# A fused attention and FP4 feed-forward layer: earlier rstd chain, split projections for the last two chunks, another order of work

## The diff under test

The rstd of the second span of tiles (4 to 7) is taken from ScalarE's square root, as the first already is, and VectorE does the statistics and steps of both before the maxima of the second and third weights; it normalises tiles 0 to 3 itself, where ScalarE had two of them. The projections of the last two chunks (numbers 2 and 3) become three fp32r products each; ScalarE writes the high parts, GpSimd the low parts of xn and of the three weights. The low parts of k and q of chunks 0 and 1, and of the gate and up weights, move from GpSimd to VectorE. Tile 15 gets x added on GpSimd ahead of its down product, which VectorE adds last, and down(15) becomes TensorE's last product. Chunk 1 is projected earlier and the feed-forward tiles start later in the list, and the lists of all engines and the order of the banks follow. Each engine waits for all output tiles before it reads the flag that decides on a slow second pass.

```diff
-    highs = [("kT", 0), ("wgT", 0), ("wuT", 0), ("kT", 1), ("qT", 1), ("kT", 2), ("qT", 2), ("qT", 3), ("kT", 3)]
-    lows = []
-    pool_lows = [("k", 0), ("k", 1), ("q", 1), ("k", 2), ("q", 2), ("q", 3), ("k", 3)]
+    highs = [("kT", 0), ("kT", 1), ("qT", 1), ("wgT", 0), ("wuT", 0), ("kT", 2), ("kT", 3), ("qT", 2), ("qT", 3)]
+    lows = [("k", 0), ("q", 1), ("k", 1)]
+    pool_lows = [("k", 2), ("k", 3), ("q", 2), ("q", 3)]
     xq_lows = [c for c in range(chunks) if (c + 1) * PER_CHUNK > split_ffn_from]
 
...
-    pool_outs = [0, 1, 2, 3, 4, 5, 6, 7, 8, 11, 13, 12, 10, 14, 15, 9]
+    pool_outs = [0, 2, 1, 3, 4, 5, 6, 7, 8, 11, 12, 10, 13, 9, 14]
     dve_outs = []
-    out_order = [0, 1, 2, 3, 4, 5, 6, 7, 8, 11, 13, 12, 10, 14, 15, 9]
+    fused_outs = [15]
+    split_qkv = [2, 3]
+    attn_highs = ['qT', 'kT', 'vT']
+    attn_lows = ['qT', 'kT', 'vT']
+    out_order = [0, 2, 1, 3, 4, 5, 6, 7, 8, 11, 12, 10, 13, 9, 14, 15]
...
-    root_spans = [0]
+    root_spans = [0, 1]
...
-    act_norms = [2, 3, 4, 5, 6, 7, 8, 9, 10, 11, 12, 13, 14, 15]
-    dve_norms = [0, 1]
+    act_norms = [4, 5, 6, 7, 8, 9, 10, 11, 12, 13, 14, 15]
+    dve_norms = [0, 1, 2, 3]
...
+            if pool_outs:
+                engine.wait_ge(out_done, len(pool_outs))
+            if dve_outs:
+                engine.wait_ge(dve_out_done, len(dve_outs))
+            if fused_outs:
+                engine.wait_ge(fused_out_done, len(fused_outs))
...
+            def add_x(t):
+                pool.wait_ge(bank_copied, copy_place[("z", order.index(t))] + 1)
+                pool.tensor_tensor(z_sb[:, t, :], z_sb[:, t, :], x_sb[:, t, :], ALU.add).then_inc(x_added, 1)
...
+            def low_attn(kind):
+                n, w = ("qT", "kT", "vT").index(kind), {"qT": wq_sb, "kT": wk_sb, "vT": wv_sb}[kind]
+                pool.wait_ge(attn_high_done, attn_highs.index(kind) + 1)
+                pool.tensor_tensor(attn_low[:, n, :], w[:, :], attn_high[:, n, :].bitcast(F32),
+                                   ALU.subtract).then_inc(attn_low_done, 1)
+
+            def low_xn(c):
+                pool.wait_ge(bank_copied, copy_place[("xnT", c)] + 1)
+                pool.tensor_tensor(xn_low[:, c % 2, :], xn_T[:, c % 2, :], xn_high[:, c % 2, :].bitcast(F32),
+                                   ALU.subtract).then_inc(xn_low_done, 1)
...
-                    empty(("xnT", c), xn_T[:, c % 2, :])
+                    if c >= 2:
+                        act.wait_ge(bank_filled, max(place[(k, c - 2)] for k in ("qT", "kT", "vT")) + 1)
+                    empty(("xnT", c), xn_T[:, c % 2, :], high=xn_high[:, c % 2, :] if c in split_qkv else None)
...
+                    if c >= 1:
+                        act.wait_ge(bank_filled, place[("vo", c - 1)] + 1)
...
+            def high_attn(kind):
+                n, w = ("qT", "kT", "vT").index(kind), {"qT": wq_sb, "kT": wk_sb, "vT": wv_sb}[kind]
+                act.wait_ge(attn_weights_loaded[kind], 16)
+                act.activation(attn_high[:, n, :], w[:, :], ACT.Copy).then_inc(attn_high_done, 1)
...
+            def add_down(j):
+                n = place[("down", j)]
+                dve.wait_ge(bank_filled, n + 1)
+                dve.wait_ge(x_added, fused_outs.index(j) + 1)
+                dve.tensor_tensor(z_sb[:, j, :], shared[n % 3][:, :d], z_sb[:, j, :], ALU.add).then_inc(fused_out_done, 1)
...
+            def low_weights(n, key):
+                dve.wait_ge(high_done, highs.index((key, 0)) + 1)
+                dve.tensor_tensor(w_low[:, n, :], w_T[:, n, :], w_high[:, n, :].bitcast(F32),
+                                  ALU.subtract).then_inc(w_low_done, 1)
...
-            tile_stats(0); tile_stats(1); tile_stats(2); tile_stats(3); mean_and_variance(0); tile_stats(4)
-            rstd_step(0, 0); weight_max(0); rstd_step(0, 1); block_scales(w_quant, 0); rstd_step(0, 2)
-            weight_max(1); rstd_step(0, 3); weight_max(2); rstd_step(0, 4); block_scales(w_quant, 1); rstd_finish(0)
-            block_scales(w_quant, 2); layer_norm(0); block_inverse(w_quant, 0); layer_norm(1)
-            block_inverse(w_quant, 1); block_inverse(w_quant, 2); tile_stats(5); tile_stats(6); tile_stats(7)
-            max_x(0); add_magic(w_quant, 0); mean_and_variance(1); take_magic(w_quant, 0); tile_stats(8)
...
+            tile_stats(0); tile_stats(1); tile_stats(2); mean_and_variance(0); tile_stats(3); tile_stats(4)
+            mean_and_variance(1); mean_and_variance(2); mean_and_variance(3); mean_and_variance(4); tile_stats(5)
+            tile_stats(6); tile_stats(7); rstd_step(0, 0); mean_and_variance(5); mean_and_variance(6)
+            mean_and_variance(7); rstd_step(0, 1); rstd_step(1, 0); rstd_step(0, 2); weight_max(0); rstd_step(0, 3)
+            block_scales(w_quant, 0); rstd_step(0, 4); rstd_step(1, 1); rstd_finish(0); rstd_step(1, 2)
+            layer_norm(0); layer_norm(1); rstd_step(1, 3); layer_norm(2); layer_norm(3); rstd_step(1, 4)
+            tile_stats(8); rstd_finish(1); mean_and_variance(8); tile_stats(9); block_inverse(w_quant, 0); max_x(0)
...
+            row_max(15); add_magic(h_quant, 15); add_ffn(12); take_magic(h_quant, 15); invert_sum(15)
+            dequantise(h_quant, 15); add_ffn(13); add_ffn(14); add_down(15); add_ffn(15)
...
-                    pe.matmul(bank((kind, c))[:, :], w[:, :], xn_T[:, c % 2, :], start=True,
-                              stop=True).then_inc(bank_filled, 1)
+                    if c in split_qkv:
+                        n = ("qT", "kT", "vT").index(kind)
+                        after(attn_low_done, attn_lows.index(kind) + 1)
+                        after(xn_low_done, split_qkv.index(c) + 1)
+                        mm = split_product(bank((kind, c))[:, :], w[:, :], attn_high[:, n, :], attn_low[:, n, :],
+                                           xn_T[:, c % 2, :], xn_high[:, c % 2, :], xn_low[:, c % 2, :], True, True)
+                    else:
+                        mm = pe.matmul(bank((kind, c))[:, :], w[:, :], xn_T[:, c % 2, :], start=True, stop=True)
+                    mm.then_inc(bank_filled, 1)
...
-            gram(); fill_qkv("xnT", 0); keep_busy(6); sum_bound(); fill_qkv("kT", 0); fill_qkv("qT", 0)
-            fill_qkv("vT", 0); score(0); fill_weights("wgT", 0); fill_qkv("vo", 0); score(1); turn_p(0, 0)
-            fill_weights("wuT", 1); score(2); turn_p(1, 0); attend(0); fill_weights("wdT", 2); attend(1); score(3)
-            turn_p(2, 0); fill_xq(0); attend(2); turn_p(3, 0); gate_up(0); fill_qkv("xnT", 1); attend(3)
-            fill_qkv("qT", 1); fill_qkv("vT", 1); gate_up(1); fill_qkv("xnT", 2); fill_qkv("kT", 1)
...
-            turn_p(14, 0); score(15); turn_h(14); turn_h(15); attend(14); down(14); turn_p(15, 0); down(15)
-            attend(15)
...
+            gram(); fill_qkv("xnT", 0); keep_busy(6); fill_qkv("qT", 0); fill_qkv("kT", 0); fill_qkv("xnT", 1)
+            sum_bound(); score(0); fill_qkv("vT", 0); fill_qkv("kT", 1); turn_p(0, 0); score(1); fill_qkv("vo", 0)
+            fill_qkv("qT", 1); fill_weights("wgT", 0); turn_p(1, 0); score(2); attend(0); fill_qkv("vT", 1)
+            attend(1); fill_xq(0); score(3); turn_p(2, 0); fill_qkv("vo", 1); fill_weights("wuT", 1); score(4)
+            turn_p(3, 0); attend(2); fill_xq(1); attend(3); score(5); turn_p(4, 0); turn_p(4, 1); gate_up(0)
+            fill_weights("wdT", 2); attend(4); turn_p(5, 1); score(6); turn_p(5, 0); gate_up(1); fill_qkv("xnT", 2)
+            attend(5); turn_p(6, 0); score(7); gate_up(2); turn_p(6, 1); fill_qkv("xnT", 3); fill_qkv("kT", 2)
...
+            turn_h(15); attend(15); down(14); down(15)
...
```

More of the change, by code:

```diff
@@ L81, in layer_kernel @@
     fills = [
[12 rows of a table removed]
[11 rows of a table added]
+        ("down", 13), ("hT", 15), ("z", 15), ("down", 14), ("down", 15),
     ]
@@ L103, in layer_kernel @@
     magics = [
-        ("w", 0), ("w", 1), ("w", 2), ("x", 0), ("x", 1), ("h", 0), ("x", 2), ("h", 1), ("x", 3), ("h", 2),
+        ("w", 0), ("x", 0), ("w", 1), ("x", 1), ("w", 2), ("h", 0), ("h", 1), ("x", 2), ("h", 2), ("x", 3),
         ("h", 3), ("h", 4), ("h", 5), ("h", 6), ("h", 7), ("h", 8), ("h", 9), ("h", 10), ("h", 11), ("h", 12),
@@ L158, in layer_kernel @@
         xq_high, xq_low = sb("xq_high", [P, tiles * P], F32R), sb("xq_low", [P, tiles * P], F32R)
+        if split_qkv:
+            xn_high, xn_low = sb("xn_high", [P, 2, CHUNK], F32R), sb("xn_low", [P, 2, CHUNK], F32R)
+            attn_high, attn_low = sb("attn_high", [P, 3, d], F32R), sb("attn_low", [P, 3, d], F32R)
         q_high, q_low = sb("q_high", [P, tiles * P], F32R), sb("q_low", [P, tiles * P], F32R)
@@ L211, in layer_kernel @@
         high_done = sem("high_done")
+        attn_high_done = sem("attn_high_done")
+        attn_low_done = sem("attn_low_done")
+        xn_low_done = sem("xn_low_done")
         xq_low_done = sem("xq_low_done")
@@ L246, in layer_kernel @@
         dve_out_done = sem("dve_out_done")
+        x_added = sem("x_added")
```

(153 more changed lines are left out.)

25 lines of the change are left out of this document (removed), and 23 rows, old and new, of the table fills.

## What the kernel has to compute

```python
x = L0_attn_x                                   # (2, 1024, 128), float32
xn = _layernorm(x)
# attention: causal, one head of 128, per batch of 1024 rows
q, k, v = relu(xn @ Wq + bq), relu(xn @ Wk + bk), relu(xn @ Wv + bv)
e = einsum('bqd,bkd->bqk', q, k) / sqrt(128) - 10000 * causal
e = exp(e - max(e)); attn = e / sum(e)
a = relu(einsum('bqk,bkd->bqd', attn, v) @ Wo + bo)
# feed-forward: activations and weights go through FP4 in blocks of 16
gate, up = fp4_linear(xn, w_gate), fp4_linear(xn, w_up)   # 352 wide
f = fp4_linear(silu(gate) * up, w_down)
return x + a + f
# fp4_linear(x, w): scale = max(max|block|/6, 1e-12); each value is rounded to
# {0, .5, 1, 1.5, 2, 3, 4, 6} * scale with its sign; then x_q @ w_q.T
```

## The kernel as it stood

| | before |
|---|---|
| median of 3 runs | 110.64 us (110.45 to 110.65) |
| profiled execution | 110.14 us, span 108.3 us |
| TensorE matmul (PE) busy | 97.0 us, 90% |
| VectorE (DVE) busy | 87.6 us, 81% |
| ScalarE (ACT) busy | 79.4 us, 73% |
| GpSimd (POOL) busy | 62.2 us, 57% |
| chain that ended last | PE 86%, ACT 5%, POOL 3%, DVE 1% |

### Its profile

One profiled execution on the slowest core, in us unless ns is written; L12 is line 12 of the kernel. 1 busy time (PEld: TensorE's weight loads), 2 busy tenths in 40 slices (PEclk: granted clock), 3 DMA queues, 4 the chain that ended last, 5 costly groups with the idle time before them and its releaser, 6 DMA issues.

```text
span 108.3 us, 2237 instructions
## 1 busy us (share of the span) xinstructions
PE 97.0 (90%) x682; PEld 84.2 (78%) x682; DVE 87.6 (81%) x291; ACT 79.4 (73%) x188; POOL 62.2 (57%) x94
## 2 busy tenths in 40 slices
PE   0994997966999999999999999999999999999930
PEld 0793464556684998688989998998999999999920
DVE  1399988897999799979899699969999499998310
ACT  0568798799999999889838749757755677866710
POOL 6007879823369998987945729851661507333340
PEclk9999999999999999999999999999999999999998
DMA  1991000000000000000000011000010000000120
GB/s 39 333 284 53 3 0 0 6 0 3 0 0 0 0 0 24 6 0 3 0 20 7 21 32 30 24 0 24 6 48 0 0 0 15 16 0 3 48 80 26
DMA packets 6493, 3.12 MB, mean 29 GB/s; under 512 B 912, under 2 KB 6480, under 8 KB 6480
## 3 DMA queue, kind: packets, MB, share of 16 engines
q1 hardware_dynamic: 5568, 2.43, 7.9%
q10 hardware_dynamic: 912, 0.54, 1.6%
HBM read 1.92 MB, written 1.05 MB: 27 GB/s over the span
## 4 chain that ended last, share of the span: by engine, by line
PE 86%; ACT 5%; POOL 3%; issue 1%; DVE 1%; POOLq 1%; ACTq 0%
PE shared L937 15%; PE shared L1040 14%; PE shared L1055 10%; PE shared L968 9%; PE gate L977 6%; PE shared L961 4%; PE scores L946 3%; PE scores L948 3%; PE scores L947 3%; PE scores L945 3%; PE gate L946 3%; PE up L946 2%; PE up L947 2%; PE gate L948 2%; PE up L948 2%; PE gate L947 2%
## 5 line engine op out<-in xcount | busy, mean ns | idle before, releaser
L433 POOL TENSOR_TENSOR h_q<-h_round,h_stat 128x352 f32<-128x352 f32 x15 | 12.0, 802 | 18.7 <-DVE h_round L739 18.6
L1040 PE MATMUL shared<-v_wo,p_T 128*128 128x128 f32 x144 | 18.6, 276 | 0.0
L1040 PEld LDWEIGHTS shared<-v_wo,p_T 128*128 128x128 f32 x144 | 17.4, 192 | 0.6 <-ACT p_T L505 0.4
L505 ACT ACTIVATE p_T<-shared 128x512 f32<-128x512 f32 (+3 forms) x24 | 11.7, 495 | 4.6 <-PE shared L937 4.6
L774 DVE TENSOR_REDUCE neg_max<-scores 128x1 f32<-128x128 f32 (+7 forms) x16 | 12.0, 747 | 1.9 <-PE scores L1010 1.7
L1055 PE MATMUL shared<-w_T,h_T 128*128 128x128 f32 (+1 forms) x96 | 13.1, 276 | 0.0
L425 POOL TENSOR_TENSOR h_norm<-h_sb,h_stat 128x352 f32<-128x352 f32 x15 | 11.8, 788 | 2.2 <-DVE h_stat L727 2.1
L581 ACT ACTIVATE p_sb<-scores,neg_max 128x128 f32<-128x128 f32 (+7 forms) x16 | 11.8, 740 | 1.0 <-DVE neg_max L774 0.8
L1055 PEld LDWEIGHTS shared<-w_T,h_T 128*128 128x128 f32 (+1 forms) x96 | 11.9, 191 | 0.1
L574 ACT ACTIVATE tanh_g<-gate 128x352 f32<-128x352 f32 x16 | 7.4, 465 | 6.1 <-PE up L948 6.0
L937 PE MATMUL shared<-ident,p_sb 128*128 128x128 f32 x72 | 11.4, 273 | 0.0
(11 more groups left out here) (134 smaller groups left out, 270.8 us busy)
## 6 DMA issues: line engine op xcount, KB each, us to landing
x_sb<-in_L_attn_x_dram SPq DMA_DIRECT2D x4, 256.0 KB, 3.6
out_dram<-z_sb SPq DMA_DIRECT2D x16, 64.0 KB, 1.5
w_raw<-in_L_ffn_w_down_dram ACTq DMA_DIRECT2D x1, 176.0 KB, 4.0
w_raw<-in_L_ffn_w_gate_dram ACTq DMA_DIRECT2D x1, 128.0 KB, 3.5
w_raw<-in_L_ffn_w_up_dram ACTq DMA_DIRECT2D x1, 128.0 KB, 4.0
wq_sb<-in_L_attn_Wq_dram SPq DMA_DIRECT2D x1, 64.0 KB, 3.6
wk_sb<-in_L_attn_Wk_dram SPq DMA_DIRECT2D x1, 64.0 KB, 3.8
wv_sb<-in_L_attn_Wv_dram SPq DMA_DIRECT2D x1, 64.0 KB, 3.9
```

The lines of the kernel that those rows point to most:

```text
L433: pool.tensor_tensor(by_block(q.q[j]), by_block(q.rounded[j]), spread(q.stat[j][3], n), ALU.mult).then_inc(q.quantised_done, 1)
L505: act.activation(dst, shared[n % 3][:, src], func, **kw).then_inc(bank_copied, 1)
L1040: mm = pe.matmul(z_bank[:, :d], p_T[:, p % 2, k * P:(k + 1) * P], v_wo[:, order[p] // per_batch * per_batch + k, :], start=(k == 0), stop= ...
```

## Forecast, written ahead of the run

TensorE was taken to bound the kernel from 26.6 to about 103 us, and to wait before that. Savings of 1.2 + 0.4 + 1.0 + 0.4 = 3.0 us took 110.64 to 107.6 us, range 105.6 to 109.6.

## Timing with the edit

Run time went down by 5.5%.

| | before | after |
|---|---|---|
| median | 110.55 us (109.86 to 110.65, 4 runs) | 104.42 us (103.81 to 104.80, 4 runs) |
| profiled execution | 110.14 us, span 108.3 us | 104.79 us, span 103.0 us |
| PE / DVE / ACT / POOL busy us | 97.0 / 87.6 / 79.4 / 62.2 | 96.9 / 88.7 / 79.2 / 61.3 |

The ratio is 0.9453, with a 95% interval of 0.9384 to 0.9522.

What follows compares the result with a forecast made beforehand.

Steps and rivals of the forecast that it cites:

- Early stretch: Before 26.6 us: chunk 1's projections, scores and attention come forward into TensorE's idle time, crediting 1.0 of 2.80 us.
- End: After the last down product: a single VectorE addition follows, the POOL step and its handover fall away, saving 0.4 us.
- Split projections: In the saturated stretch: six projections as three products each, 0.69 instead of 0.89 us, give back 1.2 us.
- Start: First transposes: about 0.4 us earlier, with weight maxima behind the chain and all four tiles normalised on VectorE.
- feared loss: Middle: VectorE delivers gated products late and TensorE waits, about 111.8 us; chance 0.12 for slower by over 0.2%.

## Afterwards

### Why the prediction was wrong in size

The direction was right: the kernel became faster, and from 26.6 us to its last product TensorE is idle for only 0.02 us. The forecast was a gain of 3.0 us; it was 6.1 by the medians and 5.3 between the two profiled spans. The main cause is that TensorE's waits in the early stretch, before 26.6 us, were nearly all removed: between its first projection and its last product its idle time fell from 2.80 to 0.39 us, 2.41 of the 5.3. The second is an end that is 1.8 us shorter, of which some 1.3 to 1.6 come from the waits for the outputs, which the forecast passed over. These are the two steps that failed, each too small by 1.4 us. The split projections and the start came out smaller than forecast, so the sum hides part of the misses.

**Early stretch, put at 1.0 us; it gave 2.41.** The forecast credited part of the idle time, because ScalarE was already busy 11.36 of 12.60 us there and was taken for a limit. ScalarE did fill up, to 12.37 of 12.60, but its free 1.2 us were enough: the kernel before lost its time to single waits of TensorE (1.6 us for the low part of tile 0's gate input, 0.6 for an exponential, 0.3 and 0.2 for others), and chunk 1's transposes, projections and scores, all independent of those, now stand between them. With chunk 1's work held back behind the attention of tile 3, TensorE was idle 3.12 us between 11.59 and 26.60 instead of 0.37. The earlier rstd of tiles 4 to 7 was not taken back alone, so what it adds to this is not known.

**What the idle time leaves out.** TensorE's busy time in the middle fell by 1.54 us, more than the 0.68 of the split projections. Most of the rest are early waits too. The profile shows a product of 128 columns as 0.27 us long, while such products start 0.11 us apart when TensorE is full, so a wait behind one looks too short: before tile 0's gate product it is 1.6 us by the idle time and 1.9 from start to start. Here is an estimate from the start times of the two traces, with every product priced at the usual spacing of its form (0.11 us for 128 columns; for 512 columns 0.23 for an fp32r product and 0.43 for each of the two that make up an fp32 one). It puts the waits before 26.6 us at 4.6 us in the kernel before and 1.3 after, those behind it at 0.8 and 1.1, and the products at 0.9 us less. Of the 3.95 us of the middle, the early waits are then about 3.3.

**End, put at 0.4 us; it gave 1.83.** The forecast counted the engine steps between the last product and the last store, and these shrank as forecast, from 1.01 to 0.66 us. It took the rest of the tail for fixed, and that was not so: the issue of the last store took 1.88 us where the median took 0.34. Adding only the waits for the outputs to the kernel before took its tail from 4.53 to 2.92 us and its time from 110.42 to 109.08; taking them out of the changed kernel brought a 1.70 us issue back and lengthened the tail from 2.70 to 4.03. In both traces with a long issue, a 16 KB packet of the instruction queue starts 0.09 and 0.17 us before it, and the issue ends 0.36 to 0.37 us after the packet does; in the traces without one the packet comes after the last store. In five of the six profiled kernels the packet starts 0.74 to 0.77 us after TensorE's branch on the flag, in the changed kernel 1.31. That the packet is what holds the store up is read from this timing; that the waits remove the delay is shown. The section "Instruction fetch mechanics" of the Trainium skill's page "Runtime: NRT & Kernel Launch" says that a sequencer fetches code in 16 KiB blocks by a DMA queue of its own, and that a taken branch forces such a fetch when its target lies outside the two blocks held. The 16 KB packets behind the branch agree. Over the whole tail, the new order of the end was worth 2.92 - 2.70 = 0.2 us with the waits in both kernels, and 4.53 - 4.03 = 0.5 without.

**Split projections, put at 1.2 us; they gave 0.68.** The mechanism was right, and the price was too high. The forecast took 0.89 us for an fp32 projection and 0.69 for the three products of a split one. The 0.89 had a seam with a neighbour in it: where three fp32 projections stand in a row in the kernel before, they take 2.58 us, 0.86 each (two instructions to a projection):

```profile
32.80 2.58 PE shared L968 x6
```

With the projections of chunks 2 and 3 as fp32 again and all else kept, the stretch from the first projection to the last product grew from 88.71 to 89.39 us. Each of the six takes 0.16 us less when it is split, 0.97 in all, but TensorE then waits 0.29 us more. The larger part, 0.18 us before 46.84, ends when ScalarE has copied chunk 2's q out of the bank that the next transposes need, and ScalarE is busy 15.00 of 15.00 us between 40 and 55. The cause of the other 0.1 us is not shown.

**Start, put at 0.4 us earlier; in the profiled executions the first projection came 0.48 later.** Here the pair of executions was unlucky. TensorE first runs 36 products of constants as a warm-up, and then the Gram products (squares of Wq and Wk, for the bound on the scores). In the kernel before ScalarE squares their results and only then normalises its two tiles, so the start hung on the warm-up and not on the rstd alone. In two traces of that order, with warm-ups that ended at 7.84 and 8.56 us, the first projection came at 11.11 and 11.82, each 3.3 us after. In the new order VectorE normalises all four tiles without that detour, but the warm-up of the changed kernel's profiled execution ended only at 9.47; the transposes followed it at 9.75, as against 9.76 before, and the projection 2.1 us after it. In the three other traces of the new order the first projection came at 11.36, 10.94 and 10.60. So 0.4 us is not refuted as a mean, and the profiled pair misses it because one warm-up was 1.6 us longer than the other.

**The feared loss did not come.** The forecast feared that VectorE, with five more differences, would deliver the gated products late. It kept up: the one wait of TensorE behind 26.6 us that the traces pin down, 0.18 us, is for ScalarE.

### What to carry to other kernels

When the limiting engine is idle in one stretch, list its single waits there and ask whether independent work can stand between them; here ScalarE, at 90% of that stretch, still had room for it. Read the tail store by store: here one issue far over the median was worth 1.6 us, and a flag read and branch that an engine reached early could be put behind the last output. Size a replaced instruction by a run that swaps only it, and then look for what it uncovers on the next engine. Compare stretches that begin after the warm-up, which here repeat to 0.01 us where whole runs differ by 1 us, and count a wait from start to start, as the idle time can leave out part of it.

### What the runs showed of the hardware

The warm-up of TensorE took a different time in each of the six profiled executions, although its program is the same 36 products. First the kernel before, then the one after, the warm-up and six later products (durations in ns min/median/max):

```profile
L977 PE MATMUL gate<-ident,ident_bf x42: 272/273/421, 2.5 to 10.8; 128*128 128x256 bf16 x42
```

```profile
L1036 PE MATMUL gate<-ident,ident_bf x42: 272/421/421, 2.5 to 10.7; 128*128 128x256 bf16 x42
```

Products of 256 columns start 213 ns apart at first and 109 ns apart later, the 1.2 and the 2.4 GHz level. The view shows a granted clock of 1.00 throughout, but the clock records in the traces only begin at 5.11 us in the kernel before and at 8.44 in the kernel after, where the spacing falls. After the first, 12 steps were at the lower level in the kernel before and 28 in the kernel after, 15 to 25 in the profiled executions of the four other kernels. 16 steps more at 0.104 us come to 1.66 us, which fits the 7.00 instead of 5.38 us that the 36 products took.

With a 16 KB packet of the instruction queue in flight, an issue on the sync engine took 1.88 and 1.70 us instead of 0.34; that the fetch is what delays the other engine's transfer is read from the timing.

With chunk 1 held back, TensorE was busy 6.29 of 10.40 us from 26.60 us on, at a granted clock of 1.00. Then the clock stood at 0.50, the 1.2 GHz level, up to 40.5 us, while TensorE was busy throughout:

```profile
26.60:37.00 10.40, 6.29 (x28) 3.80 (x27) 3.68 (x10) 5.03 (x10) 0.00 (x0) 1.00 0.00 0
37.20:40.50 3.30, 3.30 (x15) 3.15 (x15) 2.08 (x5) 1.65 (x4) 2.02 (x2) 0.50 0.00 0
```
